# Three changed orders of work in a four-layer attention kernel: squares, weight sums, first scores

## What was changed

Three orders change, and no instruction is added or taken away. On TensorE, l1's first of four key and value products (the chunks of third) moves behind the transposes of queries and keys, and the first scores come ahead of the other three chunks. On ScalarE, in the last group but one of l2 and l3, the squares of the next group's queries come ahead of the exponentials, as in the groups before. On VectorE, the two halves of weight_sums leave the ends of l2's groups 9 and 10: one goes into group 10 ahead of the row maxima of group 11, the other into group 11 ahead of its weight cut. The first hunk is TensorE's attention, the second ScalarE's, the others VectorE's.

```diff
--- before.py
+++ after.py
@@ -937,7 +937,8 @@
                     second()
                 for k in range(KD):
                     queries(n0 + 1, k)
-                third(0)
+                if l is not L1:
+                    third(0)
                 queries_T(n0)
                 if not jobs:
                     queries(n0 + 2, 0)
@@ -945,8 +946,10 @@
                     keys_T(jobs[1])
                 for j in jobs[2:3]:
                     kv_product(j)
-                third(1)
+                third(0 if l is L1 else 1)
                 scores(n0)
+                if l is L1:
+                    third(1)
                 for j in jobs[3:]:
                     kv_product(j)
                     keys_T(j - 1)
@@ -1243,12 +1246,10 @@
                 third()
                 for n in range(n0, l.end):
                     out, query = pieces_ahead(n)
-                    if n0 < n < l.end - 2:
+                    if n0 < n < l.end - 1:
                         squares(n + 1)
                     if n > n0:
                         exps(n)
-                    if n0 < n == l.end - 2:
-                        squares(n + 1)
                     cut_until(out, split_chunks(out) - 1)
                     if query > out and n > n0 and n < l.end - 1:
                         cut_until(query, 0)
@@ -1802,9 +1803,13 @@
                             hat(n + 1)
                     if n == n0:
                         kT_out(late_job(l))
+                    if l is L2 and n == l.end - 1:
+                        weight_sums(slice(2, 4))
                     cut_until(out, split_chunks(out) - 1)
                     if n > n0 and query > out:
                         cut_until(query, 1)
+                    if l is L2 and n == l.end - 2:
+                        weight_sums(slice(0, 2))
                     if n + 1 < l.end:
                         row_max(n + 1)
                     if n == L3.end - 1:
@@ -1812,8 +1817,6 @@
                     oT_rest(n)
                     if l is L2 and n0 < n < n0 + 5:
                         dequantise(n - n0 - 1)
-                    if l is L2 and n0 + 5 <= n < l.end - 1:
-                        weight_sums(slice(2 * (n - n0 - 5), 2 * (n - n0 - 4)))
                 last()
 
             def last_weights_lo(k):
```

## What the kernel has to compute

```python
x = x + xattn0(layernorm(x), ctx)          # windowed, 8 heads
x = x + lora_experts0(layernorm(x))
x = x + xattn1(layernorm(x), ctx)          # l1: 16 heads of 96, 4 key heads, keys = ctx and x
x = x + lora_experts1(layernorm(x))
x = x + xattn2(layernorm(x), ctx, mask)    # l2: 32 heads of 128, 8 key heads, keys = ctx
x = x + dense_and_experts2(layernorm(x))
x = x + xattn3(layernorm(x), ctx)          # l3: 32 heads of 128, 8 key heads, keys = ctx and x
x = x + dense_4bit(layernorm(x))           # weight = nibble * scale + zero, then x @ weight.T + bias

def xattn(h, kv):                          # l2 and l3; l1 has no rms_norm
    q = rms_norm(heads(h @ Wq)) * q_norm_w
    k = rms_norm(heads(kv @ Wk)) * k_norm_w
    v = heads(kv @ Wv)
    p = softmax(q @ k.T / sqrt(head_dim))
    return merge(p @ v) @ Wo
```

## The kernel as it stood

| what | value |
|---|---|
| median of 3 runs | 300.96 us |
| the profiled execution, its own time | 300.69 us |
| its span, slowest core | 298.8 us |
| spans of the 8 cores | 297.3 to 298.8 us |
| granted TensorE clock, all cores | 1.0 of full speed |
| TensorE matmul busy | 284.4 us, 95% |
| VectorE busy | 202.0 us, 68% |
| ScalarE busy | 180.4 us, 60% |
| GpSimd busy | 139.1 us, 47% |
| chain that ended last | PE 74%, DVE 10%, ACT 4%, issue 4%, DMA 4%, POOL 3% |

### Its profile

One profiled execution on the slowest core, in us unless ns is written; L12 is line 12 of the kernel. 1 busy time (PEld: TensorE's weight loads), 2 busy tenths in 40 slices (PEclk: granted clock), 3 DMA queues, 4 the chain that ended last, 5 costly groups with the idle time before them and its releaser, 6 DMA issues.

```text
span 298.8 us, 4358 instructions; the slowest of 8 cores (297.3 to 298.8 us)
## 1 busy us (share of the span) xinstructions
PE 284.4 (95%) x1331; PEld 190.2 (64%) x1331; DVE 202.0 (68%) x407; ACT 180.4 (60%) x583; POOL 139.1 (47%) x121
## 2 busy tenths in 40 slices
PE   7799999999999999999999999999999999999895
PEld 5268953576766536666677665556657777777664
DVE  2889847324986676689989777785246877763573
ACT  1345236217888456688877555246587988995661
POOL 1508502504544516666676434314362777661352
PEclk9999999999999999999999999999999999999999
DMA  6999604689598593626787675400330666762001
GB/s 163 283 327 331 226 0 140 178 273 291 185 296 273 196 287 114 236 78 225 261 284 260 236 257 181 192 1 3 140 140 0 232 219 257 245 227 90 0 3 35
DMA packets 10230, 55.02 MB, mean 184 GB/s; under 512 B 1056, under 2 KB 2848, under 8 KB 4960
## 3 DMA queue, kind: packets, MB, share of 16 engines
q1 hardware_dynamic: 9920, 54.46, 54.7%
q10 hardware_dynamic: 288, 0.29, 0.4%
HBM read 54.48 MB, written 0.26 MB: 183 GB/s over the span
## 4 chain that ended last, share of the span: by engine, by line
PE 74%; DVE 10%; ACT 4%; issue 4%; DMA 4%; POOL 3%; DVEq 0%; SPq 0%; POOLq 0%; ACTq 0%
PE ps_y L899 7%; PE ps_oT L566 6%; PE ps_s L844 6%; PE ps_oT L876 4%; PE ps_pT L566 3%; PE ps_y L566 3%; PE ps_qb L796 3%; PE ps_qb L798 3%; PE ps_qb L797 3%; PE ps_qT L829 2%; PE ps_y L919 2%; PE ps_y L907 2%; PE ps_y L908 2%; PE ps_qa L796 2%; DMA kv_ring<-in_l_kv 2%
## 5 line engine op out<-in xcount | busy, mean ns | idle before, releaser
L1315 POOL TENSOR_TENSOR w_lo<-w_raw,w_hi 128x512 fp32r<-128x512 f32 (+1 forms) x64 | 87.8, 1387 | 54.6 <-ACT w_hi L1016 35.4
L1016 ACT ACTIVATE w_hi<-w_raw 128x512 fp32r<-128x512 f32 (+1 forms) x124 | 69.7, 621 | 5.2 <-PE ps_y L919 5.1
L1442 DVE TENSOR_TENSOR w_lo<-w_raw,w_hi 128x512 fp32r<-128x512 f32 (+1 forms) x60 | 57.8, 978 | 5.9 <-ACT w_hi L1016 5.5
L1305 POOL TENSOR_TENSOR q_rnorm<-q_meansq,minus_half 128x4 f32<-128x4 f32 x16 | 20.6, 1286 | 32.4 <-DVE q_meansq L1482 32.3
L899 PE MATMUL ps_y<-w_raw,oT_full 128*128 128x512 f32 x64 | 30.1, 593 | 0.0
L907 PE MATMUL ps_y<-w_hi,oT_hi 128*128 128x512 f32 x44 | 24.0, 545 | 0.0
L844 PEld LDWEIGHTS ps_s<-kT_l,qT 128*128 128x128 f32 (+1 forms) x160 | 19.7, 191 | 5.8 <-issue 5.0
L1305 POOL TENSOR_TENSOR k_rnorm<-k_meansq,minus_half 128x2 f32<-128x2 f32 x12 | 8.4, 699 | 30.6 <-DVE k_meansq L1482 30.5
L844 PE MATMUL ps_s<-kT_l,qT 128*128 128x128 f32 (+2 forms) x160 | 21.6, 278 | 0.6
L1193 ACT ACTIVATE scores<-ps_s,minus_max 128x128 f32<-128x128 f32 x48 | 17.0, 377 | 4.9 <-DVE minus_max L1725 4.8
L899 PEld LDWEIGHTS ps_y<-w_raw,oT_full 128*128 128x128 f32 x64 | 11.9, 189 | 9.7 <-issue 8.7
(11 more groups left out here) (288 smaller groups left out, 643.5 us busy)
## 6 DMA issues: line engine op xcount, KB each, us to landing
w_raw<-in_l_q SPq DMA_DIRECT2D x16, 1024.0 KB, 6.2
w_raw<-in_l_o SPq DMA_DIRECT2D x16, 1024.0 KB, 6.0
kv_ring<-in_l_kv SPq DMA_DIRECT2D x8, 1024.0 KB, 8.9
w_raw<-in_l_q SPq DMA_DIRECT2D x4, 768.0 KB, 16.2
w_raw<-in_l_o SPq DMA_DIRECT2D x4, 768.0 KB, 8.0
kv_ring<-in_l_kv SPq DMA_DIRECT2D x2, 768.0 KB, 8.9
f_w<-in_f_ar SPq DMA_DIRECT2D x1, 1296.0 KB, 9.4
small<-in_small SPq DMA_DIRECT2D x1, 594.0 KB, 16.4
```

What stands on the lines that cost most here:

```text
L1016: return act.activation(out, in_, ACT.Copy)
L1305: return pool.tensor_tensor(out, in_, mhalf[:, 0:n], ALU.pow)
L1315: pool.tensor_tensor(lo, raw, hi.bitcast(F32), ALU.subtract).then_inc(sem("w_lo_pool"), 1)
L1442: return dve.tensor_tensor(out, in0, in1, ALU.subtract)
```

## Measured

Change in run time: -0.76%.

The changed kernel takes 298.87 us (median of ten runs) against 301.0 us of the kernel before, run beside it. The ratio is 0.9924, with a 95% interval from 0.9904 to 0.9943: 2.3 us gained (0.0076 x 301.0), by the interval 1.7 to 2.9 us. One run of each kernel (316.58 and 336.57 us) was far slower than its others: the medians, which lie 2.1 us apart, count it, the ratio does not. The forecast was 299.4 us, a gain of 1.6 us.

The account below looks back on a forecast made before the run. TensorE, busy 95% of the span, was taken as the bound, so only its waits for VectorE and ScalarE could be won. Gains of 0.82 + 0.64 + 0.16 = 1.6 us off 300.96 gave 299.4 us, range 298.7 to 300.2.

Parts of the forecast that it names:

- three places: l2's last two groups, l3's last group but one, l1's first scores: 0.82, 0.64 and 0.16 us of TensorE waiting gained.
- The step that failed: Waits priced at TensorE's recorded idle time: 0.45 and 0.37 us in l2, 0.16 us in l1.
- Two gates in l2: l2's last group but one: weight sum gone and squares earlier bring q_hat about 0.9 us sooner, removing the 0.45 us wait.
- two waits of 0.41 us: l3's last group but one: both go, since squares first fill ScalarE's idle time and probabilities come about 0.5 us sooner.
- a new wait of the values: l3's last group but one: values then wait about 0.2 us for pT's copy, leaving net 0.64 us.
- The way to slower: l2: first weight sum starts late behind the weight cut, delays last row maxima by 1.21 us: 302.2 us; slower 0.04.

## Afterwards

### Why the prediction was right in its places and short in its size

**The main cause.** The gain of 2.3 us is stall time that went in three places where TensorE waited for VectorE's results: 1.36 us in l2's last two groups, 0.59 us in l3's, 0.37 us in l1's first group. These are lengths from the start of one fixed product to the start of another, on all eight cores; everything between and behind the three places kept its length within 0.01 us, so the gain reached the end. The forecast had named these places and the chains that end the waits. Its range (298.7 to 300.2 us) holds the measured 298.87 us, but narrowly: 2.32 us off its 300.96 us would be 298.64.

**The step that failed: the recorded idle time was taken for the cost of a stall.** The forecast priced each wait at the idle time that its row records: 0.82 us in l2 (0.45 + 0.37), 0.16 us in l1. They brought 1.36 and 0.37. A matmul's record ends later than the next one starts in an unbroken stream: in l1 the query products start 0.17 to 0.18 us apart while each is recorded with 0.34 us. Idle time is counted from the end of the record, but a stall takes from the stream all the time since the next start was due, so this overhang of 0.16 us comes on top. Another 0.05 to 0.06 us goes behind the stall: the transposes that had waited take longer to the next start, 0.49 us against 0.44 in l1 and 0.28 against 0.22 in l2's last group. With both added the terms fit:

- l1: 0.16 + 0.16 + 0.05 = 0.37 us, as measured; 0.32 of it lies between the last query product and the transposes (0.50 us before, 0.18 after). With l1's scores moved alone the group gained 0.37 us, not 0.16.
- l2's last group: 0.37 + 0.16 + 0.06 = 0.59 us (to the transposes 182.12 - 181.69 = 0.43 us after, 0.96 before). With the weight sums moved alone the kernel gained just these 0.59 us in l2.
- l2's last group but one: 0.45 + 0.22 = 0.67 us at the transposes of q_hat (0.89 us behind those of the probabilities before, 0.22 after). The 0.22 is both parts together: the two transposes ahead are recorded with 0.44 us and take 0.22 where nothing waits.

The last two make 1.26 of l2's 1.36 us; the rest are small shifts of the products beside them. Directly shown, in l2: one more product of 0.65 us, put into the wait recorded as 0.45 us in the kernel before, left the two groups at 13.39 us against 13.40 without it.

The Trainium skill, page "Perfetto Trace Analysis", section "Tensor Engine Instruction (MATMUL, LD_WEIGHTS)", says that the profiler estimates a TensorE instruction's end from its size and a memory delay and does not observe the array's drain. The trace agrees as far as it can: records of neighbouring products overlap by 0.16 us. The Trainium skill, page "TensorE: Matmul & The Clock Gate", section "Step-by-step: what each phase is for", has the drain of one product overlap the fill of the next, so that only an isolated product shows it; the overhang of 0.16 us that is lost only at a stall fits that, though no run here shows the drain by itself.

**Two gates in l2: right.** The forecast held that q_hat, the normed queries, comes about 0.9 us sooner because the weight sum is gone from VectorE and ScalarE takes the squares first, both. Counted from the first projection product of the group it came 0.92 us sooner. With the sums moved alone the 0.45 us wait stayed, since the mean square then waited for the squares (VectorE idle for 1.11 us before it), and l2 gained 0.59 us, in its last group. With the squares first alone it stayed too, since the weight sum held VectorE until 174.44 us, and l2 gained 0.09 us. Both together, with the rest of the change, brought 1.36 us.

**l3: the sum came close by luck, as errors cancel.** The forecast had two waits of 0.41 us gone, less about 0.2 us for a new wait of the values for the copy of the transposed probabilities: 0.64 us (these terms make 0.62). Measured were 0.59 us, the same with the squares first alone. By their start times the two waits cost 0.57 and 0.62 us (1.00 - 0.43 and 1.06 - 0.44). But both were only shortened. The transposes of the probabilities still start 0.63 us after the filler product (it only fills time) ahead of them, where 0.43 would be free of waiting, and those of q_hat 0.60 us behind them, where 0.44 would be. The values come 0.74 us after the transposes of q_hat, where it was 0.50. That makes 0.57 + 0.62 - 0.20 - 0.16 - 0.24 = 0.59 us. The first wait stays in part because, in the timeline after, the probabilities are ready at 276.42 us (275.73 + 0.69), while the stream was due for them at 276.28 (275.85 + 0.43): counted from the first projection product of the group they came 0.36 us sooner, not the forecast 0.5, as the exponentials ended 0.82 us later, not 0.7.

**The way to slower did not happen.** The feared case was that the first weight sum, at its new place behind the weight cut, pushes the last row maxima by its whole 1.21 us. It ran from 176.94 to 178.15 us, and the row maxima's chain began at 178.74, after 0.59 us of idle time on VectorE. The second sum, ahead of the last weight cut, cost nothing that the lengths show.

### What to carry to other kernels

Price a stall of a pipelined engine from start to start, against the same pair of instructions where nothing is waited for; the recorded idle time leaves out the overhang of the last record and the slower restart, here 0.2 us per wait and over half of the cost of the shortest one (0.16 us recorded, 0.37 us lost). Where an instruction waits for two results that come at about the same time, moving one of them does not shorten that wait: here the weight sum ended at 174.71 us and the squares at 174.67, and either move alone left the wait of 0.45 us as it was. When a total moves by about as much as it scatters, compare the stretches between fixed instructions: in each of six executions they agreed over all cores within 0.07 us of their median, while the first 64 us of the kernel scattered by over 1 us.

### What was not expected of the hardware

A product of 384 float32 columns, 0.65 us long from start to start, ran for nothing inside a wait recorded as 0.45 us. And of the 300 us of this eight-core program only the opening scattered: up to the last query product of l1's second group the cores took between 63.62 and 66.57 us over the six executions, at a granted clock of 0.999 to 1.000; behind it each stretch, up to 96 us long and with transfers running, repeated within 0.07 us of the median of its execution.
